# Cross-attention and routed experts on one core: queries folded into the keys, half-array products, one written order

**Trace summary.** The page is one execution under the profiler, slowest core; times in us unless marked ns, Lnnn a source line. Parts: engine busy times, 40 slices in busy tenths (PEclk is TensorE's granted clock), DMA queues, the critical chain, the costliest instruction groups (busy, mean ns, idle before and its releaser), DMA issues.

```text
span 146.4 us, 3033 instructions
## 1 busy us (share of the span) xinstructions
PE 117.7 (80%) x844; PEld 106.5 (73%) x851; DVE 98.6 (67%) x321; ACT 70.2 (48%) x353; POOL 58.3 (40%) x84
## 2 busy tenths in 40 slices
PE   5939599979999997998979947889188999899030
PEld 5826488957799997996969927878088899789020
DVE  5379976477755987859688899898081837666210
ACT  0210181968939291943919317357115186565100
POOL 8429690220142423055520347136303605646610
PEclk9995999999999999999999999999959999999975
DMA  4893999999999000000100001101103322210000
GB/s 120 274 337 84 280 280 276 273 222 295 367 291 298 32 0 0 7 0 0 39 0 4 2 0 37 37 21 41 50 7 76 80 70 63 65 43 14 14 17 7
DMA packets 17610, 15.09 MB, mean 103 GB/s; under 512 B 1256, under 2 KB 14756, under 8 KB 17584
## 3 DMA queue, kind: packets, MB, share of 16 engines
q1 hardware_dynamic: 16528, 13.10, 33.7%
q0 software_dynamic: 672, 1.07, 2.3%
q10 hardware_dynamic: 384, 0.62, 1.6%
HBM read 8.92 MB, written 6.19 MB: 103 GB/s over the span
## 4 chain that ended last, share of the span: by engine, by line
PE 44%; DVE 20%; ACT 18%; issue 10%; DMA 3%; POOL 1%; DVEq 0%; ACTq 0%; POOLq 0%
ACT probs L642 15%; PE bank L804 9%; PE bank L816 8%; PE bank L896 5%; PE bank L714 4%; PE bank L925 4%; PE bank L852 4%; DMA x_tok<-in_x 3%; PE bank L721 3%; DVE q_T L1064 3%; DVE neg_max L1234 3%; PE bank L911 2%; DVE vo L1223 2%; PE bank L870 2%; DVE row_of L1132 1%
## 5 line engine op out<-in xcount | busy, mean ns | idle before, releaser
L642 ACT ACTIVATE probs<-bank,neg_max 128x64 f32<-128x64 f32 x120 | 35.7, 350 | 19.0 <-DVE neg_max L1234 19.0
L538 POOL TENSOR_TENSOR probs<-probs,inv_sum 128x512 f32<-128x512 f32 x15 | 15.6, 1043 | 42.3 <-DVE inv_sum L1260 42.3
L642 ACT ACTIVATION_READ_ACCUMULATOR probs<-bank,neg_max 128x1 f32 x120 | 29.1, 243 | 0.0
L816 PE MATMUL bank<-w_sb,zero_padded 128*128 x104 | 15.2, 293 | 4.4 <-issue 4.0
L896 PE MATMUL bank<-zero_padded,q_T 128*128 128x128 f32 x128 | 16.9, 275 | 2.1 <-DVE q_T L1064 1.5
L612 ACT ACTIVATE zero_padded<-bank,b_stage 128x128 f32<-128x128 f32 x52 | 14.8, 373 | 7.8 <-PE bank L804 7.8
L714 PE MATMUL bank<-normed_T,wq_sb 128*128 128x256 f32 x64 | 17.7, 410 | 0.2 <-ACT normed_T L593 0.2
L925 PE MATMUL bank<-vo,probs_T 128*128 128x128 f32 x128 | 15.9, 277 | 2.1 <-DVE probs_T L1240 2.0
L896 PEld LDWEIGHTS bank<-zero_padded,q_T 128*128 128x128 f32 x128 | 16.8, 192 | 0.9
L925 PEld LDWEIGHTS bank<-vo,probs_T 128*128 128x128 f32 x128 | 14.9, 192 | 3.0 <-issue 2.8
L816 PEld LDWEIGHTS bank<-w_sb,zero_padded 128*128 128x128 f32 x104 | 13.4, 202 | 5.0 <-issue 4.9
(11 more groups left out here) (162 smaller groups left out, 199.1 us busy)
## 6 DMA issues: line engine op xcount, KB each, us to landing
regions<-empty_row SPq DMA_DIRECT2D x1, 4224.0 KB, 21.4
w_sb<-in_L_ffn_W SPq DMA_DIRECT2D x1, 2048.0 KB, 26.1
vo<-regions SPq DMA_DIRECT2D x15, 66.0 KB, 1.8
x_tok<-in_x SPq DMA_DIRECT2D x2, 256.0 KB, 4.9
wq_sb<-in_L_xattn_Wq ACTq DMA_DIRECT2D x1, 512.0 KB, 4.2
wk_sb<-in_L_xattn_Wk SPq DMA_DIRECT2D x1, 512.0 KB, 7.4
wv_sb<-in_L_xattn_Wv SPq DMA_DIRECT2D x1, 512.0 KB, 8.2
wo_sb<-in_L_xattn_Wo SPq DMA_DIRECT2D x1, 512.0 KB, 9.1
```

The source lines that it names most:

```text
L538: pool.tensor_tensor(p, p, inv, ALU.mult).then_inc(signals["normalised"], 1)
L642: last = act.activation(probs[:, n % 2, r, c], score_bank[n % 2][r][:, c], ACT.Exp, bias=neg_max[:, n % 2, r, i:i + 1], accum_out=row_sum[ ...
L816: last = pe.matmul(banks[2 + i % 2][:, 0:D].unsqueeze(1), hidden[:, i % 2, c * P:(c + 1) * P], w2_sb[:, bass.ds(e, 1), c * D:(c + 1) * D], ...
```

**Timings so far.**

| | us |
|---|---|
| median of 3 runs | 148.31 (147.99 to 149.36) |
| the profiled execution, its span | 146.4 |
| TensorE busy in it | 117.7 |
| VectorE busy in it | 98.6 |
| ScalarE busy in it | 70.2 |
| GpSimd busy in it | 58.3 |

**Reference program.**

```python
h = layernorm(x)
q, k, v = heads(h @ Wq + bq), heads(ctx @ Wk + bk), heads(ctx @ Wv + bv)
scores = where(mask, -inf, q @ k.T / sqrt(64))
x = x + merge(softmax(scores) @ v) @ Wo + bo
h = layernorm(x).reshape(1024, 128)
probs = softmax(h @ w_gate + b_gate)
e, p = argmax(probs), max(probs)
y = relu(h @ W1[e] + b1[e]) @ W2[e] + b2[e]      # for each token its one expert
x = x + y * p
```

**Patch.** Nearly the whole program is written anew; the arithmetic is the reference's.

- **Folded queries.** Per head, Wq times the visible keys is formed once (G, "fold": 128 x 64), and the score is the normalised x times it. There are no query products, no query banks and no mask products: the host places bq in the place of the first column of Wq and a one in that of the first feature, the other columns have the first one subtracted (`wd`), and the mask is added to one row of the fold when it leaves PSUM (`GdD`). One 512-column product gives a bank of 8 heads (S).
- **Half-array products.** Keys and values are no longer padded. G has a contraction of 64, once on the upper and once on the lower half of the array, in alternating banks. U (value times Wo) has a contraction of 64 and 64 output partitions.
- **Host-turned inputs.** The host lays out x, the mask as pairs of bytes, the context, the weights and one array of small vectors as the chip holds them. The mask is loaded first, and the branch comes ahead of the normalisation.
- **One written order.** `SHORT` lists all steps, for all engines, up to the last of 13 tiles, and each engine runs those of its own (`run`); `done` finds the semaphore value for each dependence. The letters: K, V, G, U, S products; X, T, R turns; O output; mx maximum; ex eight exponentials; sb, ew, sm subtraction, one wide exponential, sum; iv, nm inverse and normalisation; endings dD and dA evacuation on VectorE or ScalarE; x1 token row; bn, ag, pw statistics; L, ch, N, se, pl, ps, sc routing; et, lt tables; ns, st, MT, MH, re, MY, pr, fi, sr a tile's steps. Seven of 16 score banks go by sb, ew, sm.
- **Four early tiles.** The early table is made at 768 tokens (groups of 4, 2, 1, 1 tiles) and gives four; 13 tiles are straight code, and only more stand behind branches. The warm-up products within the program are gone; eight stand at its start.

```diff
+GROUPS = [[0, 1, 2, 3], [4, 5], [6], [7]]
+NORM_GROUPS = [[0, 1], [2, 3], [4, 5, 6, 7]]
+EARLY_GROUPS = 2
+EARLY = 4
+STATIC = 13
...
+SHORT = """
+ks:0 co:0 K:0 wd:0 wd:1 K:1 KdA:0 bs:0 K:2 KdA:1 bs:1 K:3 KdA:2 bs:2 G:0 KdA:3 px:0 px:1 G:1 nx:0 px:2 GdD:0 X:0 V:0
+XdA:0 GdD:1 xb:0 GdD:2 VdA:0 G:2 GdD:3 G:3 GdD:4 S:0 GdD:5 GdD:6 V:1 GdD:7 U:0 VdA:1 mx:0 S:1 nx:1 ex:0 UdD:0 X:1 S:2
...
+class Order:
+
+
...
+        self.steps = steps_of(text)
+        self.position = {step: at for at, step in enumerate(self.steps)}
...
-                    yield "last_turn", held, 0
-                    yield "last_turn", held, 1
-                    yield "logits", b - 1
...
-                    yield "warm_up", 3, banks[2]
-                    yield "early_turn", 0
-                    yield "early_stage", 0
-                    yield "normalise", b
...
+            sp.dma_start(mask_pairs[:], mask).then_inc(mask_loaded, 16)
+            sp.dma_start(first_row_pairs[:], mask[0, 0, (SK - TAIL) // 2:SK // 2].partition_broadcast(P)).then_inc(
+                first_row_loaded, 16)
+            sp.dma_start(ctx_T[:], ctx_tail).then_inc(ctx_loaded, 16)
+            sp.dma_start(wk_sb[:, 0:HD // 2], Wk[:, 0:HD // 2]).then_inc(wk_loaded[0], 16)
+            sp.dma_start(wk_sb[:, HD // 2:HD], Wk[:, HD // 2:HD]).then_inc(wk_loaded[1], 16)
+            sp.dma_start(x_tok[:, QT:NT, :], x[:, QT:NT, :]).then_inc(x_loaded[1], 16)
             sp.dma_start(wv_sb[:], Wv).then_inc(wv_loaded, 16)
-            sp.dma_start(wo_sb[:], Wo.rearrange("(m p) d -> p m d", p=P)).then_inc(wo_loaded, 16)
-            sp.dma_start(wg_sb[:], w_gate).then_inc(router_loaded, 16)
...
+            act.dma_start(x_tok[:, 0:QT, :], x[:, 0:QT, :]).then_inc(x_loaded[0], 16)
+            act.dma_start(small_sb[:], small).then_inc(small_loaded, 16)
+            act.dma_start(wqa_sb[:, 0:FT // 2, :], Wqa[:, 0:FT // 2, :]).then_inc(wq_loaded[0], 16)
+            act.dma_start(wqa_sb[:, FT // 2:FT, :], Wqa[:, FT // 2:FT, :]).then_inc(wq_loaded[1], 16)
...
+            dve.tensor_reduce(far[:], mask_pairs[:, :, 0:(SK - TAIL) // 2], AX.XY, ALU.min)
...
+            dve.scalar_tensor_tensor(out=bad[:], in0=far[:], scalar=BOTH, in1=differ[:], op0=ALU.is_lt,
+                                     op1=ALU.add).then_inc(bad_ready, 1)
...
-            warm_up(banks[0], 12)
...
+            warm_up(S0, 8)
+            pe.wait_ge(bad_ready, 1)
+            pe.matmul(OUT[0:1, 0:1], bad[:], ones[:, 0:1], start=True, stop=True).then_inc(flag_filled, 1)
...
-            def queries(bank, b, m0):
-                for m in range(m0, m0 + 2):
-                    last = pe.matmul(bank[:, (m - m0) * S:(m - m0 + 1) * S], wq_sb[:, m * P:(m + 1) * P],
-                                     normed_T[:, b * S:(b + 1) * S], start=True, stop=True)
-                return last
...
-                        pe.matmul(bank[:], ident_bf[:], mask_bias[:, j, :], start=True, stop=False, skip_group_check=True)
...
-                                last = pe.matmul(bank[:, i * 2 * W:(i + 1) * 2 * W], q_T[:, b % 2, m, j * P:(j + 1) * P],
-                                                 k_short[:, m, b, :, :].rearrange("p r k -> p (r k)"),
-                                                 start=False, stop=i == HB // 2 - 1, skip_group_check=True)
...
-                                m, values = blk, v_short[:, blk, b, :, :].rearrange("p r k -> p (r k)")
-                            last = pe.matmul(bank[:, k * D:(k + 1) * D], values, wo_sb[:, m, :], start=True, stop=True)
...
+                    elif kind == "G":
+                        for r in range(2):
+                            claim(fold_bank[i][r], done(order, "Gd", 2 * i + r))
+                        pe.wait_ge(*done(order, "Kd", i))
+                        pe.wait_ge(*done(order, "wd", i // 2))
+                        for h in range(2):
+                            for r in range(2):
+                                rows = slice(r * DH, (r + 1) * DH)
+                                last = pe.matmul(fold_bank[i][r][:, h * S:(h + 1) * S], wqa_sb[rows, 2 * i + h, 0:D],
+                                                 k_T[rows, 2 * i + h, :], start=True, stop=True)
...
+                    elif kind == "U":
+                        for r in range(2):
+                            claim(product_bank[i][r], done(order, "Ud", 2 * i + r))
+                        if i == 0:
+                            pe.wait_ge(wo_loaded, 16)
+                        pe.wait_ge(*done(order, "Vd", i))
+                        for b in range(B):
+                            for h in range(2):
+                                for r in range(2):
+                                    rows = slice(r * DH, (r + 1) * DH)
+                                    last = pe.matmul(product_bank[i][r][h * TAIL:(h + 1) * TAIL, b * D:(b + 1) * D],
+                                                     v_T[rows, 2 * i + h, b * TAIL:(b + 1) * TAIL], wo_sb[rows, 2 * i + h, :],
+                                                     start=True, stop=True)
+                        last.then_inc(ended["U"], 1)
...
+                        pe.matmul(score_bank[i % 3][:], normed_T[:, t * P:(t + 1) * P],
+                                  folded[:, t // QT, 4 * half:4 * half + 4, :].rearrange("p m k -> p (m k)"),
+                                  start=True, stop=True).then_inc(ended["S"], 1)
...
+                    elif kind == "ew":
+                        act.wait_ge(*done(order, "sb", i))
+                        act.activation(probs[:, i % PROBS, :], probs[:, i % PROBS, :], ACT.Exp).then_inc(ended["ew"], 1)
...
+                        dve.tensor_tensor(folded[:, :, i, :].rearrange("p b (h k) -> p h b k", h=2),
+                                          fold_bank[c][r][:].rearrange("p (h b k) -> p h b k", h=2, b=B),
+                                          mask_add[:].unsqueeze(1).unsqueeze(1).to_broadcast([P, 2, B, TAIL]),
+                                          ALU.add).then_inc(ended["GdD"], 1)
...
+                    elif kind == "sb":
...
+                        dve.tensor_tensor(probs[:, i % PROBS, :].rearrange("p (h w) -> p h w", w=TAIL),
+                                          score_bank[i % 3][:].rearrange("p (h w) -> p h w", w=TAIL),
+                                          neg_max[:, i % PROBS, :].unsqueeze(2).to_broadcast([P, NB, TAIL]),
+                                          ALU.add).then_inc(ended["sb"], 1)
+                    elif kind == "sm":
+                        dve.wait_ge(*done(order, "ew", i))
+                        dve.tensor_reduce(row_sum[:, i % PROBS, :], probs[:, i % PROBS, :].rearrange("p (h w) -> p h w", w=TAIL),
+                                          AX.X, ALU.add).then_inc(ended["sm"], 1)
...
-            pe.wait_ge(logits_drained, B + 1)
-            pe.matmul(work_bank[0:1, 0:E], ones_bf[:, 0:1], seen[:], start=True, stop=False)
-            pe.matmul(work_bank[0:1, 0:E], ones_bf[:, 0:1], onehot[:, 0, :], start=False, stop=True).then_inc(counts_filled, 1)
-            result_tile(0)
-            turn_rows(2)
-            hidden_tile(1)
-            hidden_tile(2)
-            result_tile(1)
...
-            warm_up(out_bank, 6)
...
-                attention(TAIL, short)
+                run(short)
+                used = pe.value_load(used_tiles[0:1, 0:1], min_val=NT, max_val=ALL)
+                from_tile(STATIC)
+                pe.nop()
...
+            def finish_tile(i):
+                dve.wait_ge(*tiles_done("pr", i))
+                dve.wait_ge(*tiles_done("MY", i))
+                dve.scalar_tensor_tensor(out=results[:, i, :], in0=result_bank[i % 2][:, 0:D],
+                                         scalar=tile_rows[:, i, PROB:PROB + 1], in1=results[:, i, :], op0=ALU.mult,
+                                         op1=ALU.add).then_inc(ended["fi"], 1)
...
+    wq_rows = Wq.T.reshape(FT, P, D).transpose(1, 0, 2)
+    laid_out = {
+        "x": x.reshape(B * S // P, P, D).transpose(1, 0, 2),
+        "mask": mask.reshape(S // P, P, SK).transpose(1, 0, 2).copy().view(np.uint8).view(np.uint16),
+        "ctx_tail": ctx[:, SK - TAIL:, :].transpose(2, 0, 1).reshape(D, B * TAIL),
+        "ctx": ctx.transpose(2, 0, 1),
...
```

More of the change, by code:

```diff
@@ L1361, in _ @@
[L1361 to L1367 removed]
+                expert.clear()
+                run(full, chained(dve_full_rest))
+                used = dve.value_load(used_tiles[0:1, 0:1], min_val=NT, max_val=ALL)
```

1848 lines of the change are left out of this document (889 added, 959 removed).

**Predicted.** The prediction took attention as bound by TensorE first and VectorE at its end, by VectorE after the change; five stretches reached 113.6 us, 3.4 of losses made span 117.0, and 1.9 more gave 119 us, range 112 to 131.

**Effect.** The edit saved 12.5% of the run time.

The changed kernel takes **130.4 us** (median of four runs, 129.3 to 131.4) against 148.6 for the kernel before on the same chip: a ratio of 0.875, 95% interval 0.867 to 0.882. The ratio leaves out runs more than 1.5% above the fastest of their kernel. The forecast was 119 with a range of 112 to 131: the sign and the range held, the forecast was 11.4 us too low. The profiled execution (129.3 us, span 126.9) is the fastest of the four, so 1.1 of the 11.4 lie between it and the median, and 2.4 lie around its span where 1.9 were assumed. Of the later kernels the ratio to the kernel before, run on the same chip, is what is compared. The pace of the first products differs from run to run: in the eight profiles whose front is the same, the first row maximum ends between 21.65 and 23.26 us. So between profiles I compare lengths of stretches, or positions where that maximum ends alike.

What follows compares the result with a forecast made beforehand.

Steps and rivals of the forecast that it cites:

- The flag: Launch to the branch: with the mask as first transfer of its queue, the flag is written at 6.3 us (bounds 4.1 and 7.3).
- Piece 2: Branch to the first row maximum: keys 5.5 us, then folds and their evacuation; ends at 20.2 us, where the old ends at 25.3.
- one of its own signs of being wrong: Between branch and first row maximum: the forecast is wrong there if a weight transfer ends the wait; such transfers cost nothing.
- Piece 3: Attention, first row maximum to last token row: VectorE the bound, 47.6 us of work at 0.918 busy, 51.9 us, to 72.1.
- The 3.4 us of losses: Added outside the stretches: 2.0 us for TensorE's lower clock and 1.4 for two VectorE operations slowed beside GpSimd.
- Piece 4: Last token row to first late hidden product: 16.7 us plus 0.9 for the first slot, ending at 89.7 (bounds 86 and 91).
- the 13 pieces in VectorE's queue: Four early tiles' normalisations, sums and weight copies around the late table: some 5 us, partly hidden, 4.3 added.
- Piece 5: Nine late tiles at 19.1 us, taken from the kernel before, then 1.4 and 3.4 us to the end at 113.6.
- The end: Last result to the end: 1.4 us to the last scatter's issue and 3.4 behind it, with no 2.99 us jump on the path.
- Serial halves: Rival: half-array products run one after another, 14.8 us more on TensorE, mostly in attention; time 130 us; chance 0.12.
- The low clock as a whole: Rival: granted clock stays near 0.5 through all of attention; 149 us, or 168 with the tiles also slow; chance 0.03.
- The rival that each change between whole and half array empties it: TensorE drains at 16 changes of 0.16 us each, 2.6 us where it is waited for; 122 us at most; chance 0.1.

**Why the prediction was right and wrong.**

**Right: the mechanism that makes the change.** The half-array products run together: 1.10 us a block, 2.56 once neighbours share a part. By the rule named in the prediction, from the Trainium skill, "TensorEngine Tiling (Array Packing)", section "Key Properties", separate tiles work in parallel, and the runs agree (1.10 against 2.56). The far jump is gone from the table. What the folded queries, the host-turned inputs and the fourth early tile give each was not tried alone. The flag at 6.35 (forecast 6.3) is luck in part: the mask was there at 3.80, 1.0 earlier than forecast, and then a second small transfer, which the sum leaves out, held VectorE for 0.83 us, up to 5.25.

**Piece 2, 1.6 short.** The mechanism was right and its size too small: the keys ran slow for 5.95 us, not 5.5. The transfers of the weights, which the forecast cost at nothing, ended the wait (8.47, forecast 7.7), one of its own signs of being wrong. Full pace was worth 1.9 us at the first maximum; it was to be had by seven products.

**Piece 3, 3.7 short.** The step that failed is "the bound is VectorE", with "ScalarE gives seven of 16 score banks to one wide exponential each and, with some 36 us, is no bound". ScalarE's total was right (34.86) and says nothing: the first five banks all go by narrow exponentials, and there it was the bound for 11 us. The exchange of one bank gave 0.7 back. Behind that TensorE was the bound for 11.7 us. VectorE's list was right (46.48 us busy, 47.6 listed), and its share, forecast over 0.9, was 0.84; TensorE was busy 49.08 us, where some 41 were listed, and its share, forecast under 0.85, was 0.88. Its list leaves out the turns of x and of the token rows and the router's products.

The 3.4 us of losses, listed apart, nearly cover the 3.7, and that is luck in part: the 2.0 for the clock were read from the stretch behind the last token row, and the clock cost 1.5 ahead of it; of two collisions at 0.7 one of 0.9 is on the path. With ScalarE's 0.7 these make 3.1; the rest is not traced. (The 71.6 us that the forecast gives for this piece before count from the start of the first maximum; from its end they are 70.9.)

**Piece 4, 1.6 short.** The step that failed is "part of it hides under the router's waits". I priced the 13 pieces in VectorE's queue by their busy time, and not by what they wait for: three of them waited for loads, and the routing waited behind them from 79.4 to 83.2. The table came 14.6 us after the last token row, forecast 13.6, and from it to the first late product it took 4.6 us, forecast 4.0. With the routing first the table came 4.5 us earlier, but the first late product only 0.9: behind that wait stand the early tiles themselves.

**Piece 5, 2.8 short.** The 19.1 us for nine late tiles were taken from the kernel before, whose queue had another order. In the new order VectorE normalised tiles too early, and waits for loads came into the path. In a regular order the tiles took 17.2, less than forecast.

**The end, 3.6 short.** The step that failed is "the 2.99 us jump ahead of the last tile has no successor on the path": it has one. At their end the engines jump over the whole other branch, which now holds 13 tiles of straight code, and its fetch costs 2.5 us behind the last scatter, most of them by a late landing; without that code the end was 3.6, near the 3.4 forecast. The other 0.9 are scatters that follow one another every 1.28 us and outlast the last result.

**The rivals.** Serial halves fell. The low clock as a whole fell: 0.97 in attention, 0.89 from 72 to 118.5 us. The rival that each change between whole and half array empties it came, at about its price for TensorE. In the kept trace the first record behind each such change starts 0.09 to 0.11 us later than the spacing in front of it, and the second comes late by another 0.05 to 0.10; where one whole-array form follows another without a wait, the first delay is 0.00. There are 12 changes and not 16, since the folds stand in two pairs: some 2 us in all, against 2.6. How much of it is on the path is not known. Beside it the work shrank as forecast, and waits in the written orders, the pace of the keys and a jump took back most of the 10 us.

**The range** held by luck in part. Its upper end was stretched to 131 for the serial halves at 130, and these fell; for what came, the forecast had nearly all of its chance between 112 and 128, and 130.4 lies above that.

**What to carry to other kernels.**

When a program is written as one order per engine, price each moved step by what it waits for, and list what stands behind it in that queue; normalisations of 0.35 us that wait for loads held up the routing behind them for 3.8 us here, and TensorE for 1.9. Give every engine's share for each stage: ScalarE was no bound by its total and the bound for 11 us at the start, and TensorE for the next 11.7. Half-array products pay when neighbours in the queue lie on different parts of the array, each block of them costs some 0.4 us for the change there and back, and code that doesn't run still costs a jump where the program must pass it.

**What the runs showed that I had not expected.**

A far jump has no fixed price. TensorE's lasts 4.0 and 3.4 us in the kernel before, 5.1 at the end of the changed kernel, and 6.1 at the start with the branches exchanged, beside transfers at 384 GB/s; on the path it cost 2.5 at the end and 5 at the start. Whether the transfers make it dearer was not tried. The fetch of code for one engine goes with a later landing of another's scatter: 2.3 to 2.7 us in the three profiles of it that were read, 0.83 or 0.84 in three without. And eight key products of 3.7 us took 5.95 us while the granted clock's column of the same profile, for want of a record, showed full speed.
